# Maxima products of a cross-attention kernel: two full-height matmuls with zero padding, or two 64-row tiles of the array

## The chip, the core and the metric

The kernel runs on one core of a Trainium2 chip. The metric is the device time of one execution in microseconds (us). Before the change the median of three runs is 516.22 us (513.42 to 516.64).

## The reference

Cut to what matters; there are 32 batches of 256 rows of `x` (width 256) and 77 rows of context (width 128), and 16 heads of 16.

```python
def xattn(x, z, Wq, Wkv, Wo):              # x is normalized over its last axis first
    Q = (x @ Wq.T).reshape(B, 256, 16, 16)
    K, V = split((z @ Wkv.T).reshape(B, 77, 2, 16, 16))
    attn = softmax(einsum('bqhd,bkhd->bhqk', Q, K) * 16 ** -0.5)
    return einsum('bhqk,bkhd->bqhd', attn, V).reshape(B, 256, 256) @ Wo.T
x = x + xattn(layernorm(x), ctx, Wq, Wkv, Wo)
x = x + ffn(layernorm(x))                  # square(relu(x @ Ws1)) @ Ws2, and an expert path
```

The softmax needs, for each of 256 query rows and each of 16 heads, the largest of 77 scores (or a value near it). The products of this case compute those scores a first time, only for their maxima.

## The kernel before, in words

A batch passes through seven stages, and one step of the schedule works on seven batches at once. `schedule` calls `step(l, a, m, c, d, f, g)` with the batches s+3, s+2, s+1, s, s-1, s-2, s-3 for s from -3 to 34. Every engine has its own `step`, written out by hand: an engine does its instructions strictly in the order of its text, and semaphores tie the engines together. `l` loads, takes the statistics of the first layer norm and builds the diagonal keys. `a` transposes and projects the queries. `a` and then `m` have their maxima made. `c` does scores, exponentials and values. `d` and `f` do the output projection and the second norm, `g` the end of the feed-forward part.

**Diagonal keys** (`diagonal_keys`, L432 to L441, GpSimd). A half `h` of the query projection holds 8 heads of 16 rows on 128 partitions. `kbd[:, par, h, :]` is a block-diagonal matrix: 128 rows by 8 blocks of 77 columns (616), and block n keeps only the 16 rows of head n. It is `kT` times `headmask` with both broadcast: two instructions of 128x616 in each step. They are built for batch `l` and first read one step later, when that batch has become `a`: `pe.wait_ge(kbd_ready, b.at(2, 2))` with `b = a` asks for the two increments of the step before. `kbd`, as `psA`'s other inputs, is double buffered by the parity of the batch.

**Maxima products** (`maxima_scores(b, j)`, L818 to L833, TensorE). `j` runs over 0 to 3: query block t = j // 2, half h = j % 2. One call is a pair of matmuls, u = 0 and 1, of which each takes the same 128x128 stationary block of `qh` and 308 of the 616 columns of `kbd`, and writes to its own bank of `psA`. In the order of TensorE's step `maxima_scores(m, 2)` follows `scores(1)`, `maxima_scores(m, 3)` follows `values(1)`, `maxima_scores(a, 0)` follows `values(3)` and stands ahead of the feed-forward's first projection (L846, `project(M1, ynT, w1r, h_done)`), and `maxima_scores(a, 1)` follows the transposes of `hr` (L942) and stands ahead of `values(5)`. Below they are called pair 2, pair 3, pair 0 and pair 1 by their j.

**What reads them** (`maximum(b, j)`, L652 to L661, VectorE). One reduction over 128x616 gives 8 maxima; the next pair waits for it (`max_ready`), since there is one `psA`. VectorE's step is: divide by the denominators (L680, L685, `on`), `low_part(0)` (L649), `ost` (L692), `low_part(1)`, `maximum(m, 2)`, statistics, `maximum(m, 3)`, `low_part(2)`, and so on, up to `maximum(a, 1)` as its last.

TensorE's other work in a step: `scores` (L791, 11 fp32r matmuls of 256 columns), `values` (L812, 66 fp16 matmuls of at most 34 columns), transposes (L837, L904, L942), projections (L846, L855, L886) and the value projection (L916, L917). L904 transposes the maxima: its stationary operand has 16 columns, so that the program gives it a tile of 128 rows by 32 columns of the array, where every other matmul of the loop has the whole 128 by 128.

Of the kernel before, what the change touches and what calls it, by code (L numbers as in the profile page):

```python
# [6 lines left out]
FP32R = mybir.dt.float32r  # L7
# [6 lines left out]
P = 128  # L14
NB, S, D = 32, 256, 256
NT = NB * S // P
LAT, NK = 128, 77
H, HD = 16, 16
# [20 lines left out]
HG = 4 * NK  # L39
# [50 lines left out]
def schedule(eng, step, between=()):  # L90


    def call(s):
        step(*(s + n for n in (3, 2, 1, 0, -1, -2, -3)))
    for s in range(-3, LOOP_FROM):
        call(Batch(0, s))
    with eng.Fori(LOOP_FROM // UNROLL, LOOP_TO // UNROLL) as i:
        for k in range(UNROLL):
            call(Batch(i, k))
    for s in range(LOOP_TO, NB + 3):  # L100
        if s in between:
            between[s]()
        call(Batch(0, s))


def build(nc, x_d, z_d, zz_d, wq_d, wk_d, wv_d, wo_d, w1r_d, ws2_d, w1_d, w2_d, ident_d, mask_d, headmask_d, sel_d, out_d):
# [4 lines left out]
    with ctx:  # L111
        def sb(name, shape, dt=FP32):
            return ctx.enter_context(nc.sbuf_tensor(name, shape, dt))

        def sem(name):
            return ctx.enter_context(nc.semaphore(name))
# [21 lines left out]
        k_out = X[:, NT - 40:NT, :].rearrange("p n c -> p (n c)")[:, 0:4 * NB * NK].bitcast(FP32R)  # L138
        kth, ktl = (k_out[:, n * 2 * NB * NK:(n + 1) * 2 * NB * NK].rearrange("p (h c) -> p h c", h=2) for n in range(2))
        kT = sb("kT", [P, 2, 2, NK])  # L140
        headmask = sb("headmask", [P, 8])
        kbd = sb("kbd", [P, 2, 2, 8 * NK], FP32R)
        kst = sb("kst", [P, 2, NSL, P], FP32R)
        qst = sb("qst", [P, 2, NSL, S], FP32R)
        st1 = sb("st1", [P, 2, 6])
# [12 lines left out]
        qh = sb("qh", [P, 2, 2, S], FP32R)  # L158
# [32 lines left out]
        def pb(name, cols):  # L191
            return ctx.enter_context(nc.psum_tensor(name, [P, cols], FP32))
# [3 lines left out]
        psA = pb("psA", 1024)  # L196
# [12 lines left out]
        kbd_ready = sem("kbd_ready")  # L209
# [36 lines left out]
        def stand_alone(eng):  # L246


            eng.sem_inc(passed[eng.engine], 1)
# [148 lines left out]
        @block.gpsimd  # L398
        def _(pool):
            nc.gpsimd.memset(mhalf[:, :], -0.5).then_inc(pool_step, 1)  # L400
            nc.gpsimd.memset(ones[:, :], 1.0).then_inc(pool_step, 1)
            nc.gpsimd.memset(kst[:, 0].bitcast(FP32), 0.0).then_inc(zeroed, 1)
            nc.gpsimd.memset(kst[:, 1].bitcast(FP32), 0.0).then_inc(zeroed, 1)
            nc.gpsimd.memset(vl[:, :, :, :], 0.0).then_inc(pool_step, 1)
            pool.wait_ge(pool_step, 3)

            def rsqrt(stats, scale, mv, ve, rs, nb, bt):
                pool.wait_ge(stats, bt.at(2, 2))
                if (bt - 1).exists:

                    pool.wait_ge(xn_ready if scale is scale1 else yn_ready, (bt - 1).at(1, 1))
                stand_alone(pool)
                nc.gpsimd.tensor_scalar(ve[:, :], mv[:, :, 1], EPS, 1.0, ALU.add, ALU.mult).then_inc(scale, 1)  # L413
                pool.wait_ge(scale, bt.at(4, 1))
                nc.gpsimd.tensor_tensor(rs[:, :], ve[:, :], mhalf[:, :], ALU.pow).then_inc(scale, 1)  # L415
                pool.wait_ge(scale, bt.at(4, 2))
                stand_alone(pool)
                for j in range(2):
                    nc.gpsimd.tensor_scalar(nb[:, j:j + 1], rs[:, j:j + 1], mv[:, j, 0:1], -1.0,
                                            ALU.mult, ALU.mult).then_inc(scale, 1)  # L420

            def split_v(b):
                pool.wait_ge(v_masked, b.at(1, 1))
                if (b - 2).exists:
                    pool.wait_ge(pv_done, (b - 2).at(6, 6))
                stand_alone(pool)
                p = b.par
                nc.gpsimd.tensor_copy(vh[:, p, :, 0:HD], vf[:, :, :]).then_inc(v_ready, 1)
                pool.wait_ge(v_ready, b.at(2, 1))
                nc.gpsimd.tensor_tensor(vl[:, p, :, 0:HD], vf[:, :, :], vh[:, p, :, 0:HD], ALU.subtract).then_inc(v_ready, 1)  # L430

            def diagonal_keys(b):  # L432
                pool.wait_ge(kT_in[b.par], b.at2(DMA))
                stand_alone(pool)
                if (b - 2).exists:
                    pool.wait_ge(sa_done, (b - 2).at(4, 4))
                    stand_alone(pool)
                for h in range(2):
                    nc.gpsimd.tensor_tensor(kbd[:, b.par, h, :].rearrange("p (h k) -> p h k", k=NK),  # L439
                                            kT[:, b.par, h, :].unsqueeze(1).to_broadcast([P, 8, NK]),  # L440
                                            headmask[:, :].unsqueeze(2).to_broadcast([P, 8, NK]), ALU.mult).then_inc(kbd_ready, 1)  # L441

            def step(l, a, m, c, d, f, g):
                if f.exists:
                    rsqrt(stats2, scale2, mv2, ve2, rs2, nb2, f)
                if l.exists:
                    rsqrt(stats1, scale1, mv1, ve1, rs1, nb1, l)
                    if isinstance(l.i, int) and l.k == 0:
                        pool.wait_ge(const1_in, NCONST * DMA)
                        for p in range(2):  # L450

                            nc.gpsimd.tensor_copy(vh[:, p, :, HD:OC], mask[:, :].unsqueeze(2)).then_inc(pool_step, 1)
                        pool.wait_ge(pool_step, 5)
                    diagonal_keys(l)
                if m.exists:
                    split_v(m)

            schedule(pool, step)
            pool.wait_ge(flag_ready, 1)
            with pool.If(pool.value_load(flag[0:1, 0:1]) != 0):  # L460
                with pool.Fori(0, NT) as t:
                    pool.wait_ge(g_stats, t + 1)
                    stand_alone(pool)
                    nc.gpsimd.tensor_scalar(ve2[:, 0:1], mv2[:, 0, 1:2], EPS, 1.0, ALU.add, ALU.mult).then_inc(g_scale, 1)
                    pool.wait_ge(g_scale, t * 3 + 1)
                    nc.gpsimd.tensor_tensor(rs2[:, 0:1], ve2[:, 0:1], mhalf[:, 0:1], ALU.pow).then_inc(g_scale, 1)
                    pool.wait_ge(g_scale, t * 3 + 2)
                    stand_alone(pool)
                    nc.gpsimd.tensor_scalar(nb2[:, 0:1], rs2[:, 0:1], mv2[:, 0, 0:1], -1.0, ALU.mult, ALU.mult).then_inc(g_scale, 1)
# [297 lines left out]
        def _(pe):  # L767
# [10 lines left out]
            def step(l, a, m, c, d, f, g):  # L778
# [39 lines left out]
                def maxima_scores(b, j):  # L818
                    if not b.exists:
                        return  # L820
                    t, h = j // 2, j % 2
                    if j == 0:
                        pe.wait_ge(kbd_ready, b.at(2, 2))
                        pe.wait_ge(qh_ready, b.at(1, 1))
                        if (b - 1).exists:
                            pe.wait_ge(v_masked, (b - 1).at(1, 1))
                    else:
                        pe.wait_ge(max_ready, b.at(4, j))
                    for u in range(2):
                        last = nc.tensor.matmul(psA[:, 512 * u:512 * u + HG], qh[:, b.par, h, t * P:(t + 1) * P],  # L830
                                                kbd[:, b.par, h, u * HG:(u + 1) * HG], start=True, stop=True)
                    last.then_inc(sa_done, 1)

                def transposes(dst, src, done):
# [16 lines left out]
                if g.exists:  # L851
                    pe.wait_ge(logits_ready, g.at(1, 1))
                    pe.wait_ge(hT_ready, g.at(1, 1))
                    for t in range(2):
                        last = nc.tensor.matmul(M1[:, t * D:(t + 1) * D], hT[:, t * P:(t + 1) * P], ws2[:, :],  # L855
                                                start=True, stop=True)
                    last.then_inc(ffn_done, 1)
                scores(1)
                maxima_scores(m, 2)
                if d.exists:  # L860

# [20 lines left out]
                if a.exists:  # L882
                    pe.wait_ge(xnT_ready, a.at(1, 1))
                    for h in range(2):
                        for k in range(2):
                            last = nc.tensor.matmul(M1[:, h * S:(h + 1) * S], wq[:, k, h * P:(h + 1) * P], xnT[:, k, :],  # L886
                                                    start=(k == 0), stop=(k == 1))
# [13 lines left out]
                if m.exists:  # L901
                    pe.wait_ge(max_ready, m.at(4, 4))
                    for t in range(2):
                        last = nc.tensor.transpose(psA[0:H, t * P:(t + 1) * P], nm[:, t, :], ident[:, :])  # L904
# [7 lines left out]
                if m.exists:  # L912
# [5 lines left out]
                                     start=True, stop=True).then_inc(v_done, 1)  # L918
# [15 lines left out]
                if f.exists:  # L934
# [6 lines left out]
                    for t in range(2):  # L941
                        last = nc.tensor.transpose(M0[:, t * P:(t + 1) * P], hr[:, t, :], ident[:, :])  # L942
# [9 lines left out]
            with pe.If(pe.value_load(flag[0:1, 0:1]) != 0):  # L952
                pe.wait_ge(experts_in, 2 * DMA)
                with pe.Fori(0, NT) as t:
                    pe.wait_ge(g_yn, t + 1)
                    for k in range(2):
                        last = nc.tensor.transpose(M0[:, k * P:(k + 1) * P], yn[:, 0, k * P:(k + 1) * P], ident[:, :])
                    last.then_inc(g_yT, 1)
                    pe.wait_ge(g_ynT, t + 1)
                    for e in range(NE):  # L960
                        pe.wait_ge(g_hT, t * NE + (e + 1))
                        for k in range(2):
                            last = nc.tensor.matmul(M1[:, 0:P], w1[:, k, e, :], ynT[:, k, 0:P], start=(k == 0), stop=(k == 1))
# [51 lines left out]
```

## Time and profile before

| | |
|---|---|
| median of 3 runs | 516.22 us |
| the profiled execution, its time | 516.42 us |
| its span, first to last instruction | 514.6 us |
| mean granted clock of TensorE | 0.949 |
| busy: TensorE matmul, its weight loads | 88%, 76% of the span |
| busy: VectorE, ScalarE, GpSimd | 77%, 69%, 41% |
| maxima products (L830) | 256 matmuls, 68.7 us busy |
| diagonal keys (L439) | 64 instructions, 76.8 us busy |
| maxima (L660) | 128 instructions, 102.0 us busy |

Busy time of TensorE is the union of records that overlap each other, so a busy engine need not be at its peak. In the timeline a line that ends in "x2" is two instructions of one kind: its duration runs from the start of the first to the end of the second. What stands in brackets is idle time of the engine ahead of the line, and what ended it.

### The profile page before, as it was taken

The page shows a single profiled execution, that of the slowest core. Times are in us where ns is not written, and L with a number is a line of the kernel's source. Part 1 is how long each engine was busy: PE and PEld are TensorE (multiplying, and loading weights), DVE is VectorE, ACT ScalarE, POOL GpSimd, SP SyncE. Part 2 cuts the span into 40 slices and gives each one's busy share as a digit, 9 for nine tenths or more (in the row PEclk, how much of TensorE's full clock was granted, in tenths as well). Part 3 has the DMA queues.
Part 4 walks back from the last instruction along what each step waited for, and adds up shares of the span by engine and source line. Part 5 has one row for each costly group of instructions (what it writes and reads, how often), then busy time and mean ns, then how long its engine had stood idle before and what let it go on. Part 6 is the DMA issues. An engine that isn't in the chain of part 4 may idle for free.

```text
span 514.6 us, 14445 instructions
## 1 busy us (share of the span) xinstructions
PE 450.4 (88%) x4292; PEld 389.1 (76%) x4292; DVE 398.3 (77%) x910; ACT 354.3 (69%) x756; POOL 208.9 (41%) x395
## 2 busy tenths in 40 slices
PE   4486789988999999999999999999999999998864
PEld 2354678877888888888888888888888888886742
DVE  5555677877888888888888888888888888876645
ACT  2524557775777887788887777777778877876631
POOL 3430343432444444444444444444544444411120
PEclk9867788998999999999999999999999999998895
DMA  7776999998899899999998989989988989885001
GB/s 239 207 214 148 257 246 296 309 262 238 192 221 216 213 212 222 223 225 226 223 227 211 213 214 220 228 201 218 223 212 212 225 211 223 204 203 128 22 21 42
DMA packets 136340, 106.12 MB, mean 206 GB/s; under 512 B 48240, under 2 KB 134352, under 8 KB 136176
## 3 DMA queue, kind: packets, MB, share of 16 engines
q1 hardware_dynamic: 136304, 105.67, 82.5%
q8 instruction: 18, 0.29, 0.2%
q14 instruction: 18, 0.15, 0.1%
HBM read 58.65 MB, written 41.22 MB: 194 GB/s over the span
## 4 chain that ended last, share of the span: by engine, by line
PE 35%; DVE 17%; issue 15%; POOL 10%; ACT 9%; DMA 8%; SPq 3%; DVEq 1%; POOLq 1%; ACTq 0%
PE M L846 10%; POOL kbd L439 7%; PE psA L830 6%; PE M L886 5%; DMA qst<-mh 5%; DVE nm L660 5%; PE psS L791 3%; DVE pl L649 3%; PE M L837 3%; DMA kT<-kt_scratch 2%; DVE ost L692 2%; POOL rs L415 2%; PE psO L812 2%; ACT hr L545 2%; PE M L942 2%
## 5 line engine op out<-in xcount | busy, mean ns | idle before, releaser
L649 DVE TENSOR_TENSOR pl<-psS,ph 128x512 f16<-128x512 f32 x192 | 122.9, 640 | 38.4 <-ACT psS L493 38.1
L491 ACT ACTIVATE ph<-psS 128x512 f16<-128x512 f32 x192 | 106.1, 553 | 31.7 <-PE psS L791 30.8
L660 DVE TENSOR_REDUCE nm<-psA 128x8 f32<-128x616 f32 x128 | 102.0, 797 | 16.7 <-PE psA L830 13.5
L493 ACT ACTIVATE psS<-psS 128x512 f32<-128x512 f32 x192 | 107.0, 557 | 0.0
L413 POOL TENSOR_SCALAR ve<-mv 128x2 f32<-128x2 f32 x64 | 12.3, 192 | 229.4 <-DVE mv L674 229.3
L791 PE MATMUL psS<-qst,kst 128*128 128x256 f32 x352 | 96.9, 352 | 6.3 <-DMA qst<-mh 4.7
L812 PE MATMUL psO<-vh,ph 128*128 128x34 f16 (+1 forms) x704 | 75.3, 181 | 6.2 <-DVE pl L649 5.9
L830 PE MATMUL psA<-kbd,qh 128*128 128x308 f32 x256 | 68.7, 351 | 13.5 <-DVE nm L660 10.9
L439 POOL TENSOR_TENSOR kbd<-kT,headmask 128x616 fp32r<-128x616 f32 x64 | 76.8, 1221 | 5.0 <-DMA kT<-kt_scratch 4.5
L812 PEld LDWEIGHTS psO<-vh,ph 128*128 128x128 f16 x704 | 57.7, 96 | 21.3 <-DVE pl L649 6.6
L812 PE MATMUL psO<-vh,pl 128*128 128x34 f16 (+1 forms) x704 | 73.0, 178 | 0.0
L812 PE MATMUL psO<-vl,ph 128*128 128x34 f16 (+1 forms) x704 | 73.0, 178 | 0.0
L791 PEld LDWEIGHTS psS<-qst,kst 128*128 128x128 f32 x352 | 60.7, 197 | 11.3 <-issue 7.3
L886 PE MATMUL M<-xnT,wq 128*128 128x256 f32 x256 | 65.1, 400 | 0.7 <-ACT xnT L499 0.7
L846 PE MATMUL M<-wo,onT 128*128 128x256 f32 x256 | 62.8, 390 | 1.3 <-ACT onT L509 1.3
L812 PEld LDWEIGHTS psO<-vl,ph 128*128 128x128 f16 x704 | 58.4, 97 | 0.8
L812 PEld LDWEIGHTS psO<-vh,pl 128*128 128x128 f16 x704 | 57.5, 96 | 0.0
L830 PEld LDWEIGHTS psA<-kbd,qh 128*128 128x128 f32 x256 | 40.7, 199 | 20.5 <-DVE nm L660 15.3
L886 PEld LDWEIGHTS M<-xnT,wq 128*128 128x128 f32 x256 | 49.6, 201 | 7.6 <-ACT xnT L499 1.3
L846 PEld LDWEIGHTS M<-wo,onT 128*128 128x128 f32 x256 | 48.0, 197 | 7.2 <-ACT onT L509 1.6
L709 DVE TENSOR_TENSOR ql<-M,qh 128x512 fp32r<-128x512 f32 x32 | 22.1, 692 | 36.1 <-ACT qh L514 36.1
L668 DVE BATCH_NORM_STATS2 st<-X 128x6 f32 (+1 forms) x128 | 47.6, 414 | 1.7 <-DMA X<-in_x 1.1
(87 smaller groups left out, 797.1 us busy)
## 6 DMA issues: line engine op xcount, KB each, us to landing
qst<-qt_scratch SPq DMA_DIRECT2D x32, 576.0 KB, 5.5
qt_scratch<-qh SPq DMA_DIRECT2D x64, 256.0 KB, 2.5
qst<-qt_scratch SPq DMA_DIRECT2D x32, 480.0 KB, 7.1
X<-in_x SPq DMA_DIRECT2D x32, 256.0 KB, 6.8
qt_scratch<-ql SPq DMA_DIRECT2D x32, 256.0 KB, 2.7
out<-ost SPq DMA_DIRECT2D x32, 256.0 KB, 5.3
qst<-mh SPq DMA_DIRECT2D x32, 176.0 KB, 4.1
kt_scratch<-X SPq DMA_DIRECT2D x3, 1232.0 KB, 9.0
```

The source lines that it names most:

```text
L439: nc.gpsimd.tensor_tensor(kbd[:, b.par, h, :].rearrange("p (h k) -> p h k", k=NK), kT[:, b.par, h, :].unsqueeze(1).to_broadcast([P, 8, NK] ...
L491: nc.scalar.activation(ph[:, e, 0:n, :], src, ACT.Exp, scale=SCALE)
L493: nc.scalar.activation(src, src, ACT.Exp, scale=SCALE).then_inc(ph_ready, 1)
L649: nc.vector.tensor_tensor(pl[:, e, 0:n, :], psS[e][:, 0:n * S].rearrange("p (n q) -> p n q", n=n), ph[:, e, 0:n, :], ALU.subtract).then_in ...
L660: nc.vector.tensor_reduce(nm[:, t, 8 * h:8 * h + 8].rearrange("p (g h) -> p g h", g=2), src, AX.X, ALU.max, negate=True).then_inc(max_read ...
L668: nc.vector.bn_stats(st[:, j, :], X[:, bass.ds(bt.index() * 2 + j, 1), :].rearrange("p a c -> p (a c)")).then_inc(own, 1)
L709: nc.vector.tensor_tensor(ql[:, a.par, :, :], M1[:, :].rearrange("p (k q) -> p k q", k=2), qh[:, a.par, :, :].bitcast(FP32), ALU.subtract) ...
L791: last = nc.tensor.matmul(psS[e][:, u * S:(u + 1) * S], kst[:, c.par, s0 + u, :], qst[:, c.par, s0 + u, :], start=True, stop=True)
L812: last = nc.tensor.matmul(o, p_[:, e, u, q], v_[:, c.par, blk:blk + nh, :].rearrange("p n c -> p (n c)"), start=(s == 0 and k == 0), stop= ...
L830: last = nc.tensor.matmul(psA[:, 512 * u:512 * u + HG], qh[:, b.par, h, t * P:(t + 1) * P], kbd[:, b.par, h, u * HG:(u + 1) * HG], start=T ...
L846: last = nc.tensor.matmul(dst[:, t * n:(t + 1) * n], src[:, k, t * P:(t + 1) * P], w[:, k, :], start=(k == 0), stop=(k == 1))
L886: last = nc.tensor.matmul(M1[:, h * S:(h + 1) * S], wq[:, k, h * P:(h + 1) * P], xnT[:, k, :], start=(k == 0), stop=(k == 1))
```

## The change

The stationary and the moving operand of each matmul of a pair are cut to 64 partitions: u = 0 takes rows 0 to 63 (heads 0 to 3 of the half), u = 1 rows 64 to 127 (heads 4 to 7). All that is left out multiplied zeros of `kbd`. Matmul u still writes 128 rows by 308 columns to its own bank. Because the start partition and the height of the operands fix the tile of the array, the two matmuls get the tiles of 64 rows by 128 columns at row 0 and at row 64. The diagonal keys need only 4 blocks of 77 columns: row group 64u to 64u+63 holds the blocks of heads 4u to 4u+3 in the same 308 columns. The number of instructions, the waits and the DMAs stay as they are; `headmask` has 4 columns in place of 8.

```diff
-        headmask = sb("headmask", [P, 8])
-        kbd = sb("kbd", [P, 2, 2, 8 * NK], FP32R)
+        headmask = sb("headmask", [P, 4])
+
+        kbd = sb("kbd", [P, 2, 2, HG], FP32R)
...
                 for h in range(2):
                     nc.gpsimd.tensor_tensor(kbd[:, b.par, h, :].rearrange("p (h k) -> p h k", k=NK),
-                                            kT[:, b.par, h, :].unsqueeze(1).to_broadcast([P, 8, NK]),
-                                            headmask[:, :].unsqueeze(2).to_broadcast([P, 8, NK]), ALU.mult).then_inc(kbd_ready, 1)
+                                            kT[:, b.par, h, :].unsqueeze(1).to_broadcast([P, 4, NK]),
+                                            headmask[:, :].unsqueeze(2).to_broadcast([P, 4, NK]), ALU.mult).then_inc(kbd_ready, 1)
...
                     for u in range(2):
-                        last = nc.tensor.matmul(psA[:, 512 * u:512 * u + HG], qh[:, b.par, h, t * P:(t + 1) * P],
-                                                kbd[:, b.par, h, u * HG:(u + 1) * HG], start=True, stop=True)
+                        half = slice(64 * u, 64 * u + 64)
+                        last = nc.tensor.matmul(psA[:, 512 * u:512 * u + HG], qh[half, b.par, h, t * P:(t + 1) * P],
+                                                kbd[half, b.par, h, :], start=True, stop=True)
...
-        "headmask": (row[:, None] // HD == np.arange(8)).astype(f32),
+        "headmask": (row[:, None] // HD % 4 == np.arange(4)).astype(f32),
```

## Rows read from the trace of the kernel before

**Rows 1.** The page, busy time of each engine, its share of the span, instructions.

```profile
PE 450.4 (88%) x4292; PEld 389.1 (76%) x4292; DVE 398.3 (77%) x910; ACT 354.3 (69%) x756; POOL 208.9 (41%) x395
```

**Rows 2.** Busy time by stage: PE, PEld, DVE, ACT, POOL; clock, DMA share, GB/s.

```profile
50.00:100.00 50.00, 43.90 (x411) 38.08 (x410) 36.54 (x82) 33.05 (x71) 20.39 (x38) 0.87 1.00 269
...
250.00:300.00 50.00, 47.52 (x488) 42.24 (x487) 41.72 (x98) 39.48 (x87) 24.25 (x44) 1.00 0.90 218
```

**Rows 3.** The page, the chain that ended last, shares of the span by line.

```profile
PE M L846 10%; POOL kbd L439 7%; PE psA L830 6%; PE M L886 5%; DMA qst<-mh 5%; DVE nm L660 5%; PE psS L791 3%; DVE pl L649 3%; PE M L837 3%; DMA kT<-kt_scratch 2%; DVE ost L692 2%; POOL rs L415 2%; PE psO L812 2%; ACT hr L545 2%; PE M L942 2%
```

**Rows 4.** The page, groups by line: busy us, mean ns | idle before, releaser.

```profile
L413 POOL TENSOR_SCALAR ve<-mv 128x2 f32<-128x2 f32 x64 | 12.3, 192 | 229.4 <-DVE mv L674 229.3
...
L830 PE MATMUL psA<-kbd,qh 128*128 128x308 f32 x256 | 68.7, 351 | 13.5 <-DVE nm L660 10.9
L439 POOL TENSOR_TENSOR kbd<-kT,headmask 128x616 fp32r<-128x616 f32 x64 | 76.8, 1221 | 5.0 <-DMA kT<-kt_scratch 4.5
```

**Rows 5.** Timeline (start us, duration us), diagonal keys and pair 0, one step.

```profile
185.95 2.40 POOL L439 TENSOR_TENSOR kbd<-kT,headmask 128x616 fp32r<-128x616 f32 x2 [0.62 <-DMA kT<-kt_scratch]
...
187.70 0.52 PE L830 MATMUL psA<-kbd,qh 128*128 128x308 f32 x2
```

**Rows 6.** Timeline, around the four pairs of one steady step.

```profile
255.75 0.57 ACT L541 ACTIVATE ynT<-M 128x512 f32<-128x512 f32 x1
...
255.92 0.18 PE L812 MATMUL psO<-vh,pl 128*128 128x34 f16 x1
256.08 0.30 PEld L830 LDWEIGHTS psA<-kbd,qh 128*128 128x128 f32 x2
256.11 0.52 PE L830 MATMUL psA<-kbd,qh 128*128 128x308 f32 x2
...
256.37 0.99 PEld L846 LDWEIGHTS M<-w1r,ynT 128*128 128x128 f32 x8
...
258.13 0.41 PE L942 MATMUL M<-ident,hr 128*128 128x128 f32 x2 [0.27 <-ACT hr L545]
258.26 0.30 PEld L830 LDWEIGHTS psA<-kbd,qh 128*128 128x128 f32 x2
258.29 0.53 PE L830 MATMUL psA<-kbd,qh 128*128 128x308 f32 x2
...
258.86 0.80 DVE L660 TENSOR_REDUCE nm<-psA 128x8 f32<-128x616 f32 x1 [0.17 <-PE psA L830]
...
259.86 0.76 DVE L685 TENSOR_TENSOR on<-psO,rden 128x256 f32<-128x256 f32 x2
...
260.73 0.42 PEld L837 LDWEIGHTS M<-ident,on 128*128 128x128 f32 x4 [0.26 <-issue]
...
263.17 0.55 PE L830 MATMUL psA<-kbd,qh 128*128 128x308 f32 x2 [0.23 <-DVE nm L660]
263.42 1.62 PEld L886 LDWEIGHTS M<-xnT,wq 128*128 128x128 f32 x8
```

**Rows 7.** Timeline, the transposes with a 16-column stationary and their neighbours.

```profile
252.29 0.11 PEld L904 LDWEIGHTS psA<-ident,nm 128*16 128x16 f32 x2
252.32 0.38 PE L904 MATMUL psA<-ident,nm 128*16 128x128 f32 x2
252.43 0.30 PEld L791 LDWEIGHTS psS<-qst,kst 128*128 128x128 f32 x2
252.45 0.48 PE L791 MATMUL psS<-qst,kst 128*128 128x256 f32 x2
```

**Rows 8.** Timeline, diagonal keys of GpSimd: two steps that lie 17 apart.

```profile
157.64 2.40 POOL L439 TENSOR_TENSOR kbd<-kT,headmask 128x616 fp32r<-128x616 f32 x2
...
390.68 2.40 POOL L439 TENSOR_TENSOR kbd<-kT,headmask 128x616 fp32r<-128x616 f32 x2
```

**Rows 9.** Timeline, a pair in the start-up, at the lower clock.

```profile
28.08 0.88 PE L830 MATMUL psA<-kbd,qh 128*128 128x308 f32 x2 [1.60 <-DVE nm L660]
```

## The prediction, as put on record before the change was run

> **What bounds the kernel now.** I read the busy times first. TensorE leads with 88% of the span, VectorE has 77%, GpSimd 41% [rows 1]. By stages there are two regimes. From 50 to 100 us the DMA engines are full (share 1.00) and TensorE has 0.87 of its clock. From about 150 us on it is as from 250 to 300 us: clock 1.00, TensorE busy 47.5 of 50 us, VectorE 41.7, GpSimd 24.3 [rows 2]. A step there takes (390.68 - 157.64) / 17 = 13.7 us [rows 8].
>
> The chain that ended last is the tempting view: it puts 7% of the span on the diagonal keys (L439) and 6% on the maxima products (L830) [rows 3]. Its 7% I reject. By the code the keys of a step are read one step later. In most steps the keys happen to end just as pair 0 begins, and the chain follows that. Where the keys came late by a DMA they ran from 185.95 to 188.35, and pair 0 started at 187.70 all the same [rows 5]. So nothing waits for them there.
>
> The real chain of a step goes, by the timeline, as follows [rows 6]. Pair 1 ends at 258.82, and VectorE starts its reduction at 258.86 after 0.17 us of idleness that this pair ended. VectorE is then busy without a gap through `on` and on to the reduction of pair 2. That releases pair 3 on TensorE (263.17), behind which TensorE streams without a wait until pair 0. The projection L846 then waits for `ynT` (255.75 + 0.57 = 256.32, first load at 256.37), a relu and the transposes L942 follow, then pair 1 again. VectorE and TensorE take turns; neither's busy share is the bound.
>
> **The keys on GpSimd.** 64 instructions of 1.221 us go from 616 to 308 columns [rows 4]. Their price at half width is between a half (0.61 us) and the whole; I take the half, as they are over a microsecond long and elementwise. That is 64 x 0.61 = 39 us off GpSimd. I cost it at nothing: they end a step before they are read, and GpSimd then idles for the statistics of VectorE, 229 us in 64 waits [rows 4]. What comes behind them on GpSimd, the split of the values, moves up by about 0.1 us, since it also waits for VectorE, and is read only in the next step. If that cover were gone, 1.2 us per step would be at stake. The narrower `headmask` and its load: nothing.
>
> **The pairs on TensorE.** The instruction count stays. The width of a stream first: the pair L791 (2 x 256 columns) spans 0.48 us [rows 7], pair 0 (2 x 308) 0.52 [rows 6]: 0.04 us for 104 columns, or 0.38 ns a column, so a stream of 308 columns is about 0.12 us. If the two streams of a pair run side by side, the second ends up to 0.12 us earlier. Weight loads limit this. The two loads of a pair span 0.30 us at 0.19 each, so the second starts 0.11 after the first [rows 6]. A second stream can't start ahead of its own weights; behind an idle engine that leaves 0.12 - 0.11 = 0.01 us. With loads already done under earlier matmuls the whole 0.12 is there. So each pair saves between 0 and 0.12 us, if nothing else happens.
>
> Where this counts, pair by pair [rows 6]:
> - Pair 0 frees TensorE for L846, whose load comes 0.05 us after `ynT`. Saved time turns into waiting for `ynT`: 0.
> - Pair 1 ends an idle stretch of VectorE, so its end counts in full. Its loads can start under the transposes L942 (258.13 to 258.54): 0.10 of at most 0.12.
> - Pair 2 is followed by 0.26 us of idleness of the loads, until `on` is ready at 260.62: 0.
> - Pair 3 begins behind 0.23 us of idleness, the bad case for loads. I take 0.03, with 0 and 0.12 as ends.
>
> That is 0.13 us a step, between 0 and 0.24. There are 23 steady steps (157.6 to 468 us at 13.7 [rows 8]), so 3.0 us. Seven earlier steps from 55 us on are partly bound by DMA [rows 2]; I give them half, 0.5 us. In the start-up pairs of 0.88 us alternate with reductions at the lower clock [rows 9]; three of them, at most 0.25 each, I leave in the bounds. Sum: 3.5 us off 516.4 (span 514.6 and 1.8 around it), or 512.9. The profiled time is 0.2 above the median, so 512.7 against 516.22.
>
> **Entering and leaving the tiles.** The array goes four times a step from the whole to 64-row tiles and back. No row before has a row tile. The nearest row has a column tile: L904. Its loads follow, and the next loads of L791 start 0.14 us after its first (252.43 after 252.29) and the matmuls 0.13 (252.45 after 252.32), while the record of L904 runs to 252.70 [rows 7]. Nobody waited for it to end. So I price the switch at nothing, its lower end; its upper end is a full wait for the records on both sides, priced under the first rival. The Trainium skill speaks against the change here: "TensorEngine Tiling (Array Packing)", Key Properties, says that changing the tiling mode drains TensorE. By that rule the result would be the first rival's 532 and not 512.7; rows 7, a change of mode as well, do not agree with it. In the other direction "TensorE: Matmul & The Clock Gate", Measured speedup vs the span model, has tiles start about 4 ns apart, loads included. By that every pair would give its full 0.12 us, and the sum would be 0.24 x 30 = 7 us, or 509. No run here has shown that yet.
>
> **Rivals.**
> 1. *The array drains at each change of mode* (slower). Place: pair 0's exit, pair 1's entry, pair 3's exit [rows 6]. Pair 0 is entered 0.02 late (256.08 against 255.92 + 0.18) and left at 256.63 - 0.12 = 256.51 where L846's load now begins at 256.37: 0.16. Pair 1 waits for L942's end, 258.54 in place of 258.26, 0.28 less 0.12: 0.16. Pair 3: L886's load at 263.72 - 0.12 = 263.60 in place of 263.42: 0.18. Together 0.5 us a step, 15 us in 30 steps: 532. Without any overlap in the pair it is 0.87 a step and 542. It decides from the point where the drain is more than 0.04 us a place. For it: the only tiles of the kernel that cut rows. Against: rows 7. Chance 27%.
> 2. *Full overlap, and TensorE's freed time is passed on at every pair*: 4 x 0.12 x 30 = 14 us, 502. For it: 47.5 of 50 us busy [rows 2]. Against: the waits behind pairs 0 and 2. 12%.
> 3. *The tiles do not overlap* (the change doesn't do what it says on TensorE, only GpSimd gets shorter): 516, from 514.5 to 518. Weight loads one after the other speak for it. 20%.
> 4. *The chain is right about the keys*: half of 7% of 514.6 us, 18 us: 498. Rows 5 speak against it. 3%.
> 5. *The clock falls*, as the array does half as many rows of work in these pairs. At 50 to 100 us the clock was 0.87 with 43.9 of 50 us busy [rows 2]; overlap takes up to 4 x 0.12 of 13.7 us, 3.5%, off the busy 47.5. A clock of 0.97 in the steady part would cost up to 3% of its TensorE share, some 6 us net: 519. 5%.
>
> The forecast itself has 33%: 509.5 to 515.
>
> **The numbers.** A difference of 1% (5.2 us) is about what can be told from no change. Faster than 511.1: rival 2, rival 4 and a third of the forecast, 0.25. Slower than 521.4: rival 1 and some of rival 5, 0.29. Within 1%: 0.46. For 8 in 10 the range reaches from 502 (leaving half of rival 2 and rival 4) to 533 (leaving the dearer half of rival 1).
>
> **What would show it.** The keys at 0.61 us, and no engine earlier for it. The pair's matmuls at 0.40 to 0.45 us for two where it was 0.52 to 0.55 [rows 6]; the next load still ahead of the pair's end. VectorE's reduction behind pair 1 starts about 0.1 us earlier in the step; `ynT` now ends an idle stretch of TensorE ahead of L846. Rival 1 shows as gaps between L942 and pair 1 and between pair 3 and L886's loads, rival 5 in the clock. A step of 13.6 us would prove me right, 14.2 rival 1.

## The result: 0.7% slower, and the profile after

The changed kernel takes 518.98 us (median of 8 runs, 517.33 to 520.25) against 515.23 us of the kernel before in 8 runs of its own. The ratio is 1.0069 with a 95% interval of 1.0045 to 1.0093. The forecast was 512.7, a gain of 0.7%. The measured time lies within the range given, and within 1% of no change, but on the wrong side. The profiled execution took 520.11 us with a span of 518.3, against 516.42 and 514.6 before.

The busy times and two groups of the page of the changed kernel; the lines answer to [rows 1] and [rows 4], and two lines of code were added, so L830 is now L832 and L439 is L440:

```profile
PE 459.3 (89%) x4292; PEld 378.3 (73%) x4292; DVE 396.7 (77%) x910; ACT 355.6 (69%) x756; POOL 176.1 (34%) x395
...
L414 POOL TENSOR_SCALAR ve<-mv 128x2 f32<-128x2 f32 x64 | 12.3, 191 | 231.6 <-DVE mv L675 231.5
...
L832 PE MATMUL psA<-kbd,qh 64*128 64x308 f32 x256 | 54.4, 419 | 13.1 <-DVE nm L661 10.8
```

The pairs are busy for 54.4 us where they had 68.7, and GpSimd for 33 us less. A mean of 419 ns beside a smaller busy time says that the two records of a pair lie on top of each other: 256 x 0.419 = 107 us of records cover 54.4. Yet TensorE's busy time as a whole rose by 9 us. Records of neighbours overlap, so a shorter pair need not shorten their union, and a gap in the streams can lie under records: those of the projections behind pair 3 are now longer (L888, 68.5 us busy, mean 414 ns, where L886 had 65.1 and 400). Busy time does not tell where the time went; the starts do.

The length of a steady step is the best gauge here. It is read from the starts of `ost` (L692, now L693), one in each step. In the timeline of the kernel before, two of them 20 steps apart:

```profile
151.59 0.68 DVE L692 TENSOR_TENSOR ost<-M,X 128x512 f32<-128x512 f32 x1
...
425.17 0.68 DVE L692 TENSOR_TENSOR ost<-M,X 128x512 f32<-128x512 f32 x1
```

And in the timeline of the changed kernel:

```profile
152.50 0.68 DVE L693 TENSOR_TENSOR ost<-M,X 128x512 f32<-128x512 f32 x1
...
428.53 0.68 DVE L693 TENSOR_TENSOR ost<-M,X 128x512 f32<-128x512 f32 x1
```

That is 273.58 / 20 = 13.68 us and 276.03 / 20 = 13.80 us: 0.12 us a step, some 3.7 us in 30 steps, which is the difference of the medians.

The steps are not all alike, and the average hides this. The loop's body holds four steps, and every fourth step is longer. In the timeline of the kernel before, one long step (261.13 to 275.23, 14.10 us) and one ordinary step (13.54):

```profile
261.13 0.68 DVE L692 TENSOR_TENSOR ost<-M,X 128x512 f32<-128x512 f32 x1
...
272.80 0.50 PE L791 MATMUL psS<-qst,kst 128*128 128x256 f32 x2 [0.30 <-issue]
...
274.62 0.69 DVE L649 TENSOR_TENSOR pl<-psS,ph 128x512 f16<-128x512 f32 x1 [0.39 <-ACT psS L493]
275.23 0.68 DVE L692 TENSOR_TENSOR ost<-M,X 128x512 f32<-128x512 f32 x1
...
288.77 0.68 DVE L692 TENSOR_TENSOR ost<-M,X 128x512 f32<-128x512 f32 x1
```

And in the changed kernel, 14.03 and 13.75 us:

```profile
262.87 0.68 DVE L693 TENSOR_TENSOR ost<-M,X 128x512 f32<-128x512 f32 x1
...
276.29 0.69 DVE L650 TENSOR_TENSOR pl<-psS,ph 128x512 f16<-128x512 f32 x1 [0.19 <-ACT psS L494]
276.90 0.68 DVE L693 TENSOR_TENSOR ost<-M,X 128x512 f32<-128x512 f32 x1
...
290.65 0.68 DVE L693 TENSOR_TENSOR ost<-M,X 128x512 f32<-128x512 f32 x1
```

An ordinary step grows from 13.53 to 13.73 us, 0.20. In the fourth, TensorE stops ahead of L791 with nothing in the profile that it waits for. In the kernel before, its next weight load starts 0.48 us after the last one of the work ahead of it (272.31 to 272.79), in the changed kernel, where that work comes later, 0.20 after it (274.26 to 274.46). So the stop takes up the delay, and the step does not grow. What makes the stop was not tried. So 0.12 is an average of 0.20 in three steps and about nothing in the fourth.

Where it goes shows in one steady step of the changed kernel's timeline. It answers to [rows 6]. The first four lines are pair 3, those from 257.33 on pair 0, those from 259.78 on pair 1:

```profile
251.16 0.19 PEld L832 LDWEIGHTS psA<-kbd,qh 64*128 64x128 f32 x2 [0.34 <-DVE nm L661]
251.16 0.41 PE L832 MATMUL psA<-kbd,qh 64*128 64x308 f32 x2 [0.23 <-DVE nm L661]
251.50 1.59 PEld L888 LDWEIGHTS M<-xnT,wq 128*128 128x128 f32 x8 [0.15 <-issue]
251.50 1.99 PE L888 MATMUL M<-xnT,wq 128*128 128x256 f32 x8
...
257.33 0.57 ACT L542 ACTIVATE ynT<-M 128x512 f32<-128x512 f32 x1
...
257.65 0.22 PEld L832 LDWEIGHTS psA<-kbd,qh 64*128 64x128 f32 x2
257.68 0.41 PE L832 MATMUL psA<-kbd,qh 64*128 64x308 f32 x2
...
258.02 0.99 PEld L848 LDWEIGHTS M<-w1r,ynT 128*128 128x128 f32 x8 [0.15 <-ACT ynT L542]
...
259.78 0.41 PE L944 MATMUL M<-ident,hr 128*128 128x128 f32 x2 [0.27 <-ACT hr L546]
...
260.12 0.19 PEld L832 LDWEIGHTS psA<-kbd,qh 64*128 64x128 f32 x2 [0.17 <-issue]
260.12 0.41 PE L832 MATMUL psA<-kbd,qh 64*128 64x308 f32 x2
...
260.57 0.80 DVE L661 TENSOR_REDUCE nm<-psA 128x8 f32<-128x616 f32 x1 [0.38 <-PE psA L832]
```

Three things are to be seen:
- The two loads of a tile pair span 0.19 us, as one does, and the two matmuls 0.41 in place of 0.52 to 0.55. Both loads and both streams run side by side.
- There is a gap on entering. The transposes L944 start at 259.78 and pair 1's loads at 260.12, 0.34 later, with 0.17 of idle load time. Before it was 258.13 to 258.26, 0.13 [rows 6].
- There is a gap on leaving. From pair 3's first load to that of the projection behind it are 0.34 us where it was 0.25, and from pair 0's to L848's 0.37 where it was 0.29. L848's load begins 0.12 us after `ynT` is ready at 257.90; before it was 0.05.

What comes of it: pair 1 ends 0.75 us after the start of the transposes ahead of it (0.69 before), and VectorE waits for it 0.38 us in place of 0.17. Only 0.06 of these 0.21 us arise at pair 1 itself; the rest is TensorE coming later to the transposes.

The averages over the same 20 steps say how much of each gap gets through. From the start of pair 3 to that of pair 0 it is 6.49 us where it was 6.47, so most of the gap behind pair 3 is gone again on the way. From pair 0 to L848's load it is 0.34 where it was 0.26, and all of it counts, as the relu and the transposes follow at the same distance (1.76 in both). From the transposes to the end of pair 1 it is 0.75 where it was 0.70.

### The profile page after: what moved, and what is told of

The parts are those of the page before. It is cut to its first block, busy times and chain, and to the rows that moved or that the text cites. A ratio compares the mean times of both kernels' runs of the same rounds, so it can differ in the third digit from the quotient of the medians.

```text
span 518.3 us, 14445 instructions
## 1 busy us (share of the span) xinstructions
PE 459.3 (89%) x4292; PEld 378.3 (73%) x4292; DVE 396.7 (77%) x910; ACT 355.6 (69%) x756; POOL 176.1 (34%) x395
## 4 chain that ended last, share of the span: by engine, by line
PE 57%; DVE 14%; issue 10%; ACT 8%; DMA 6%; SPq 3%; DVEq 2%; POOL 1%; ACTq 0%; POOLq 0%
PE M L848 17%; PE M L888 11%; PE psA L832 7%; DVE nm L661 5%; PE psS L792 5%; DMA qst<-mh 5%; PE psO L813 4%; PE M L839 4%; DVE ost L693 3%; ACT hr L546 2%; PE M L944 2%; DVE on L686 2%; DVE pl L650 2%; PE psA L918 2%; DVE rden L681 1%
## 5 line engine op out<-in xcount | busy, mean ns | idle before, releaser
L888 PE MATMUL M<-xnT,wq 128*128 128x256 f32 x256 | 68.5, 414 | 0.9 <-ACT xnT L500 0.7
L832 PE MATMUL psA<-kbd,qh 64*128 64x308 f32 x256 | 54.4, 419 | 13.1 <-DVE nm L661 10.8
L848 PE MATMUL M<-wo,onT 128*128 128x256 f32 x256 | 63.8, 394 | 1.3 <-ACT onT L510 1.3
L888 PEld LDWEIGHTS M<-xnT,wq 128*128 128x128 f32 x256 | 49.2, 203 | 12.5 <-ACT xnT L500 2.5
L848 PEld LDWEIGHTS M<-wo,onT 128*128 128x128 f32 x256 | 48.1, 197 | 7.3 <-ACT onT L510 1.7
L500 ACT ACTIVATE xnT<-M 128x512 f32<-128x512 f32 x32 | 19.1, 597 | 43.5 <-PE M L839 43.5
L416 POOL TENSOR_TENSOR rs<-ve,mhalf 128x2 f32<-128x2 f32 x64 | 45.1, 704 | 5.3
```

Source lines behind the costliest of these rows:

```text
L832: last = nc.tensor.matmul(psA[:, 512 * u:512 * u + HG], qh[half, b.par, h, t * P:(t + 1) * P], kbd[half, b.par, h, :], start=True, stop=True)
L848: last = nc.tensor.matmul(dst[:, t * n:(t + 1) * n], src[:, k, t * P:(t + 1) * P], w[:, k, :], start=(k == 0), stop=(k == 1))
```

## The experiments

The step is always read from `ost` in one profiled execution of each kernel: the average of 20 steps from the first one behind 150 us, and, of the last 16 of them, the averages of the ordinary and of the long steps. Ordinary steps of one kernel lie within about 0.1 us of each other (0.22 in the changed kernel with pair 1 moved), and their pattern repeats. Ratios are to the kernel before on the same chip, with their 95% intervals.

| kernel | median us | ratio | step us | ordinary us | fourth us |
|---|---|---|---|---|---|
| before | 514.4 to 515.4 | 1 | 13.68 | 13.53 | 14.12 |
| changed | 518.98 | 1.0069 (1.0045 to 1.0093) | 13.80 | 13.73 | 14.07 |
| tiles, wide keys | 518.84 | 1.0087 (1.0061 to 1.0114) | 13.82 | 13.74 | 14.08 |
| short keys, full height | 514.83 | 1.0013 (0.9997 to 1.0028) | 13.66 | 13.53 | 14.10 |
| both on one tile | 529.99 | 1.0307 (1.0278 to 1.0337) | 14.17 | 14.13 | 14.33 |
| tiles for pair 1 | 516.30 | 1.0025 (1.0005 to 1.0045) | 13.74 | 13.63 | 14.11 |
| tiles for pairs 0, 3 | 516.10 | 1.0013 (0.9991 to 1.0035) | 13.75 | 13.64 | 14.08 |
| tiles for pair 2 | 515.60 | 1.0013 (0.9994 to 1.0032) | 13.68 | 13.53 | 14.11 |
| tiles for pairs 0, 1, 3 | 520.03 | 1.0076 (1.0047 to 1.0105) | 13.81 | 13.73 | 14.08 |
| changed, pair 1 moved | 515.74 | 1.0000 (0.9976 to 1.0024) | 13.65 | 13.47 | 14.15 |
| before, pair 1 moved | 513.20 | 0.9959 (0.9937 to 0.9980) | 13.61 | 13.41 | 14.15 |

### Which half of the change costs

TensorE's part alone, against the kernel before:

```diff
                     for u in range(2):
-                        last = nc.tensor.matmul(..., qh[:, b.par, h, t * P:(t + 1) * P],
-                                                kbd[:, b.par, h, u * HG:(u + 1) * HG], ...)
+                        half = slice(64 * u, 64 * u + 64)
+                        last = nc.tensor.matmul(..., qh[half, b.par, h, t * P:(t + 1) * P],
+                                                kbd[half, b.par, h, u * HG:(u + 1) * HG], ...)
```

> Only TensorE's part of the change: the pairs are 64-row tiles, the diagonal keys stay 616 columns wide and GpSimd takes 2.40 us for them in a step as before. Theory (the time went on entering and leaving the tiles): 519 us, as the changed kernel, a step of 13.8 us. Rival (the shorter keys shift GpSimd's work against VectorE or the transfers and that costs the time): 515 or less, as before, perhaps 512 if the tiles alone gain.

Measured: 518.84 us, step 13.82, as the theory had it. The whole loss is there with the keys as they were.

GpSimd's part alone, against the changed kernel:

```diff
-                        half = slice(64 * u, 64 * u + 64)
+                        half = slice(0, P)
```

> Only GpSimd's part: the keys are 308 columns wide, and both matmuls of a pair are of the full height over the same 308 columns. The maxima are therefore those of sums over two heads each, and the output is not the reference's; number, shape and waits of the matmuls are those of the kernel before. Theory (the keys are off the chain): 515 us, as before, within 0.3%. Rival (keys shift other work): 519 as the changed kernel. Rival (the chain of waits was right that the keys were on the path): 498 to 505.

Measured: 514.83 us, ratio 1.0013, step 13.66. The keys take 1.36 us for two where they took 2.40, and nothing comes of it, neither gain nor loss. In the timeline of this kernel GpSimd only waits longer behind them:

```profile
264.58 1.36 POOL L440 TENSOR_TENSOR kbd<-kT,headmask 128x308 fp32r<-128x308 f32 x2
266.99 0.46 POOL L429 CAST vh<-vf 128x336 f16<-128x336 f32 x1 [1.06 <-PE psO L813]
```

The chain of waits gave the keys 7% of the span [rows 3], so halving them should have gained about 18 us; the interval allows a gain of 0.03% at most. By the code they are read one step later. The chain showed two events that happen to meet, and no dependence.

### What overlap gives, what the switch takes

Against the changed kernel, both matmuls on the tile at row 0:

```diff
-                        half = slice(64 * u, 64 * u + 64)
+                        half = slice(0, 64)
```

> Both matmuls of a pair use the tile at row 0 (heads 4 to 7 of a half get the maxima of heads 0 to 3, so the output is not the reference's). Same changes of mode, but the two can't run side by side. Theory (overlap gives back about 0.12 us in a pair, the switch takes more): the second matmul of the pair starts about 0.13 us after the first, the pair spans 0.5 us or more, and the time is 0.12 us x 3 places x 30 steps = about 10 us over the changed kernel: 525 to 531. Rival (tiles never overlapped, the matmuls' shorter span in the records is modelled): 519, as the changed kernel.

Measured: 529.99 us, step 14.17. In its timeline pair 1 is entered as late as in the changed kernel, 0.33 us after the transposes, but spans 0.54 us, and its loads 0.29:

```profile
263.00 0.41 PE L944 MATMUL M<-ident,hr 128*128 128x128 f32 x2 [0.27 <-ACT hr L546]
263.33 0.54 PE L832 MATMUL psA<-kbd,qh 64*128 64x308 f32 x2
```

This splits the difference in two. Without overlap the tiles cost 14.17 - 13.68 = 0.49 us a step. Overlap gives back 14.17 - 13.80 = 0.37, which is 0.12 for each of three pairs if they share alike. Net 0.12. In ordinary steps it is 0.60 and 0.40, net 0.20. A small part of the 0.49 need not be the switch: in the streams below two matmuls on one tile take 0.02 us more than a full-height pair.

### The price of a switch by itself

A kernel of its own, run once, with streams that wait for nothing; one of its twelve streams, with its helpers:

```diff
+            def tiles():
+                for u in range(2):
+                    r = slice(64 * u, 64 * u + 64)
+                    nc.tensor.matmul(banks[u][:, 0:308], q[r, :], k[r, :], start=True, stop=True)
...
+            for _ in range(N):
+                turn(128), tiles()  # F
```

> A kernel of its own that does nothing of the reference: it copies x to the output and meanwhile TensorE runs streams of matmuls without waits, 12 periods each after a warm-up. A: a full-height pair (2 x 308 columns fp32r). B: a pair on two row tiles. C: two matmuls on the same row tile. D: full pair, tile pair. E and F: two transposes, then full or tile pair. G: two transposes with a 16-column stationary, then full pair. H and I: two projections of 136 columns, then full or tile pair. J and K: six fp16 matmuls of 34 columns, then full or tile pair. L: 16-column transposes, then tile pair. Expected by the theory (a switch of mode costs about 0.1 to 0.2 us each way, overlap gives 0.13): A 0.26 us a period, B 0.13 to 0.2, C 0.26, D = A + B + 0.2 to 0.4, F = E + 0.1 to 0.2, I = H + 0.1 to 0.2, K = J + 0.1 to 0.2. By the rival (no drain at all; the kernel's loss comes from elsewhere): D = A + B, and F, I, K each 0.1 under E, H, J. G against E tells whether a change to a column tile costs as much: by the rule that any change of mode drains, G is over E less the shorter loads by 0.2 or more; by the rows of before it is not over E.

Lines of its timeline, TensorE's matmuls. L59 is the full-height pair, L64 the tile pair, L72 two transposes. From the top: D (full, tile, full), E (128-column transposes and full pair), F (the same with the tile pair), G (16-column transposes and full pair):

```profile
51.13 0.41 PE L64 MATMUL b<-k,q 64*128 64x308 f32 x2
51.47 0.55 PE L59 MATMUL b<-k,q 128*128 128x308 f32 x2
51.95 0.41 PE L64 MATMUL b<-k,q 64*128 64x308 f32 x2
...
61.05 0.38 PE L72 MATMUL b<-ident,w 128*128 128x128 f32 x2
61.19 0.53 PE L59 MATMUL b<-k,q 128*128 128x308 f32 x2
61.56 0.38 PE L72 MATMUL b<-ident,w 128*128 128x128 f32 x2
...
66.91 0.41 PE L64 MATMUL b<-k,q 64*128 64x308 f32 x2
67.25 0.44 PE L72 MATMUL b<-ident,w 128*128 128x128 f32 x2
67.62 0.41 PE L64 MATMUL b<-k,q 64*128 64x308 f32 x2
...
75.53 0.38 PE L72 MATMUL b<-ident,w 128*16 128x128 f32 x2
75.67 0.53 PE L59 MATMUL b<-k,q 128*128 128x308 f32 x2
76.03 0.38 PE L72 MATMUL b<-ident,w 128*16 128x128 f32 x2
```

Periods, from starts; the granted clock was 1.00 from A to K:
- A, full pairs alone (with the same pairs that warm the engine up): 73 matmuls in 10 us, 0.27 us a pair. B, tile pairs alone: 12 between 45.41 and 47.20, 0.15 a pair. C, two on the same tile: 12 between 47.20 and 50.65, 0.29.
- D: 51.95 - 51.13 = 0.82, against 0.27 + 0.15. One entry and one exit cost 0.40 us, 0.2 each: from a full pair to the tile pair 0.48 (51.47 to 51.95) in place of 0.27, and back 0.34 in place of 0.15.
- E: 61.56 - 61.05 = 0.51, F: 67.62 - 66.91 = 0.71. The tile pair costs 0.20 more than the full pair, though its own streams are 0.12 shorter.
- H and I, behind projections: 0.75 and 1.00, 0.25 more. J and K, behind six fp16 matmuls of 34 columns: 0.54 and 0.59, 0.05 more. The theory had 0.1 to 0.2 more in each of F, I and K, so I lies above it and K below.
- G: 76.03 - 75.53 = 0.50, as E. A tile that cuts only columns shows no cost. That L72 has such a tile here is read from the program; the rows show only the 16 columns. Its loads are shorter (0.23 us for two, E's 0.28), so some hundredths could hide behind them.

This is the step on which the prediction failed. The row it rested on, L904 [rows 7], shows no drain, and G agrees. A cut in rows is another matter. In the same streams the two tiles start together: B takes 0.15 us for two streams of 0.12.

The Trainium skill ("TensorEngine Tiling (Array Packing)", Key Properties) says that changing the tiling mode drains TensorE. D, F, I and K agree with it (0.2 us a switch in D), and G does not. The Trainium skill ("TensorE: Matmul & The Clock Gate", Measured speedup vs the span model) adds about 4 ns for each further tile to the time of one matmul. An estimate from that section is a pair of about one stream, 0.12 us; B's 0.15 is within 0.03 us of it.

L, 16-column transposes with tile pairs, ran at half the clock and is not compared.

### Where in the step

Tiles for some pairs only, on top of the kernel with wide keys; here for pair 1:

```diff
-                        half = slice(64 * u, 64 * u + 64)
+                        half = slice(64 * u, 64 * u + 64) if j in (1,) else slice(0, P)
```

> Tiles for pair 1 alone, wide keys, the others full height. By the two traces pair 1 ends 0.75 us after the start of the transposes ahead of it with tiles and 0.69 without: 0.06 us a step, so 515 to 517, step 13.77. If the entry were free, 512.

> Tiles for pairs 0 and 3 alone, wide keys. By the two traces what follows ends 0.08 us later behind pair 0 and 0.05 behind pair 3: 0.13 us a step as an upper value, so 516 to 518.5, step 13.75 to 13.84. Rival (pair 0 is hidden by the wait for ynT, as predicted): at most 0.05 a step, 515 to 516.

> Tiles for pair 2 alone, wide keys. It stands ahead of the wait for `on`. Theory: the switch falls into the 0.26 us of idleness ahead of the transposes of `on` and costs nothing: 514 to 516, within 0.2% of before, step 13.71. Rival (a part of the loss sits here, as pair 1 alone and pairs 0 and 3 alone have shown +0.25% and +0.13% while all four have +0.87%): 517 or more.

> Tiles for pairs 0, 1 and 3, wide keys, pair 2 full height. Theory (pair 2 costs nothing): as all four with wide keys, 518 to 519, +0.7 to +0.9%, step 13.80. Rival (pair 2 carries what is missing in the sum): 516.5, +0.4%.

By steps: pair 1 adds 0.06 us, pairs 0 and 3 add 0.07, pair 2 adds 0.00, and pairs 0, 1 and 3 together 0.13. In ordinary steps it is 0.10, 0.11, 0.00 and 0.20. The parts sum to the whole. The median of 520.03 us for pairs 0, 1 and 3 is above the 518 to 519 expected; its ratio and its step are as expected. The medians (+0.25%, +0.13%, +0.13%, +0.76%) do not contradict it, but their intervals of 0.2 to 0.3% each way are too wide to show it. Pair 2 is the one that is hidden, as the prediction had it. Pair 0 and pair 3 were not run apart. In the timeline with tiles for these two, pair 3's start to pair 0's is 6.49 us (6.47 before) and pair 0's to the next projection's load 0.34 (0.26 before), on average over 20 steps, so the larger part is pair 0's. The step of 13.75 lies at the lower end of what was expected (13.75 to 13.84), and its 0.07 us above the rival's 0.05.

### Moving pair 1 into idle time

The same edit on the changed kernel and on the one before:

```diff
                 values(4)
+                maxima_scores(a, 1)
                 if f.exists:
...
                         last = nc.tensor.transpose(M0[:, t * P:(t + 1) * P], hr[:, t, :], ident[:, :])
                     last.then_inc(hT_done, 1)
-                maxima_scores(a, 1)
```

> The changed kernel with pair 1 moved ahead of the transposes of hr, into the 0.4 us in which TensorE idles for the relu. Theory (entry into the tiles costs 0.17 us here, and the end of pair 1 sets VectorE's chain): the entry falls into the idle stretch, VectorE no longer waits 0.38 us for pair 1; the transposes of hr may start up to 0.1 us later. Step 13.81 - 0.25 = 13.55 us, 511 to 513. Rival (pair 1's end is not on the chain, only pairs 0 and 3 cost): 518 to 519.

> The kernel before with the same move and nothing else. Theory: VectorE's 0.17 us of waiting for pair 1 goes: 13.71 - 0.15 = 13.56 us, 510 to 512; the tiles then gain nothing over full pairs even with their entry hidden. Rival (the chain of the step closes through the relu and the transposes of hr, which now come later): 515 or above.

The move gives 0.15 us a step to the changed kernel (515.74 us, no longer slower than before) and 0.07 to the kernel before (513.20 us, 0.4% faster, the best of all). Both gains are smaller than expected (steps of 13.55 and 13.56 us). The largest part of what is missing lies in every fourth step: ordinary steps gain 0.26 and 0.12 us, the fourth nothing (14.15). In the timeline of the latter VectorE no longer waits for pair 1, and `hT` stands close behind:

```profile
257.50 0.52 PE L830 MATMUL psA<-kbd,qh 128*128 128x308 f32 x2
...
257.93 0.41 PE L943 MATMUL M<-ident,hr 128*128 128x128 f32 x2
...
258.37 0.39 ACT L548 ACTIVATE hT<-M 128x256 f32<-128x256 f32 x1 [0.59 <-PE M L943]
258.39 0.77 DVE L660 TENSOR_REDUCE nm<-psA 128x8 f32<-128x616 f32 x1
...
258.87 0.73 PEld L855 LDWEIGHTS M<-ws,hT 128*128 128x128 f32 x4
```

The reduction runs at once after VectorE's own work (no bracket, where 0.17 us stood in [rows 6]). `hT` ends at 258.76 and TensorE's projection L855 starts on it at 258.87. That this is what bounds the step now is a guess; no run tests it. With pair 1 out of the way in both, tiles are still 0.03 us a step behind full pairs: 13.65 against 13.61.

## Why the prediction was wrong, by its steps

**Right.** The reading of the step's loop (pair 1's end, VectorE, pair 3, TensorE, pair 0) held for three steps in four: the experiments by pair and the moved pair act where it says. The fourth has a stop of its own, which the prediction did not see. The keys at nothing held; their price of 0.61 us is 0.68 (1.36 for two). The chain's 7% was rightly set aside. Pair 2 at nothing held. The clock did not fall in the steady stage: 1.00 from 150 to 450 us.

**Wrong: "Entering and leaving the tiles", priced at nothing.** The runs show 0.49 us a step without overlap (0.60 in ordinary steps), and 0.2 us a switch in a free stream. It is what turned the forecast gain of 0.7% into a loss of 0.7%. The prediction took the value of the nearest row and kept the full drain as a rival at 27%. The nearest row was near in kind (a change of tile), but not in what matters: it cuts columns and the change cuts rows.

**Wrong in size: the overlap, 0.13 us a step.** It is 0.37 (0.40 in ordinary steps). I held that the second load of a pair starts 0.11 us after the first, whatever the tile, so that behind an idle engine only 0.01 us of overlap is left. In the tile pairs the loads start together (0.19 to 0.22 us for two where it was 0.30). Pair 3, given 0.03, spans 0.41 us in place of 0.55, behind an idle engine as well.

**Wrong: "Pair 0: saved time turns into waiting for `ynT`: 0".** This is true of a gain and not of a loss. L846 waited for the later of two, `ynT` and TensorE itself, and they were 0.05 us apart [rows 6]. A pair that is left later by 0.08 moves it, and the averages show this delay whole in the transposes that follow.

**The first rival** had the mechanism and the places: pair 0's exit, pair 1's entry, pair 3's exit. It priced them at 0.5 us a step with overlap and 0.87 without (15 us in 30 steps, which on 516.2 make 531 and not 532). Measured: 0.12 and 0.49, in ordinary steps 0.20 and 0.60. It took the drain as a wait for the ends of the records, and the pair as 0.12 us shorter. The switch comes 0.07 us before the records end: pair 1's load started at 260.12 where L944's records end at 260.19, and L888's load at 251.50 where pair 3's end at 251.57. And the pair is 0.14 us shorter (0.55 to 0.41). That is about 0.09 us less at each place than the rival had: 0.09 in place of 0.18 at pair 3's exit, 0.06 in place of 0.16 at pair 1's end, 0.08 in place of 0.16 at pair 0's exit. These three sum to 0.23. An ordinary step grows by 0.20 and the average step by 0.12, since most of pair 3's 0.09 is lost before pair 0 and every fourth step takes up the whole delay. Some 0.03 us come to it in VectorE's stretch behind pair 1; they were not traced.

Together: two effects of 0.4 to 0.5 us a step with opposite signs were each taken too small, and what is left of them is 0.12. That the change came out small, as forecast, is luck: it is the small difference of two terms that were both mis-sized, and its sign was wrong.

## What to carry to other kernels

A pair of row tiles is worth its switch only if more tile matmuls follow each other: here a pair saves 0.12 us and the way in and out costs 0.4 in a free stream, so that by these numbers it takes four pairs in a row to gain (an estimate; twelve in a row took 0.15 us each against 0.27). Where the engine idles anyway the tiles cost nothing (pair 2), and gained nothing either. Look for reordering first: moving one pair of the kernel before into an idle stretch gave 0.4% where tiles lost 0.7%. Look at single steps besides their average: here three in four lost 0.20 us and the fourth hid it. When the nearest row stands in for an operation that the trace does not have, ask which property it shares, and give the other property its own price.

## What the runs showed of the hardware

- Changing between the whole array and 64-row tiles costs 0.40 us there and back in a stream of fp32r pairs; changing between the whole array and a tile of 128 rows by 32 columns shows no cost (0.50 us a period in G, 0.51 in E).
- Behind fp16 matmuls of 34 columns the tile pair costs 0.05 us over the full pair, behind fp32 projections 0.25. The runs do not say why.
- Two matmuls on the two row tiles span 0.41 us, and 0.54 on one tile; their two loads span 0.19 us, and 0.29 on one tile.
- In the streams kernel the granted clock fell from 1.00 to about half behind stream K (fp16 matmuls and tile pairs), and stayed there through L, with matmul records covering every microsecond. Busy time, in five-microsecond windows: PE, PEld, DVE, POOL, then clock, DMA share, GB/s:

```profile
110.00:115.00 5.00, 5.00 (x74) 3.43 (x72) 0.00 (x0) 0.00 (x0) 1.00 0.00 0
115.00:120.00 5.00, 5.00 (x23) 1.84 (x20) 0.00 (x0) 0.00 (x0) 0.52 0.00 0
120.00:125.00 5.00, 5.00 (x20) 1.84 (x18) 0.00 (x0) 0.00 (x0) 0.50 0.00 0
```

So TensorE went from its upper level (2.4 GHz) to its lower (1.2) while its records covered 100% of the time. Which of the two, the tiles or the narrow matmuls, brought it there was not tried. In the kernel itself the steady clock stayed at 1.00.
